# Ordering the edges of a four-layer graph network: edge loads ahead of x, tile numbers by rounding, three products per block of 125 edges, and scatters of 128 rows

### What is the reference?

```python
def _L0_gnn_ref(x, edge_index, W, att_src, att_dst, bias, gamma, beta):
    ...
    msg = h[src] * alpha[:, :, None]
    out = jax.ops.segment_sum(msg, dst, num_segments=n)
...
edge_index = jnp.stack([src, dst])
xn = _layernorm(x, axis=-1)
x = x + _L0_gnn_ref(xn, edge_index, ...) + _L0_mix_ref(xn[None], ...)[0]
x = x + _L0_ffn_ref(_layernorm(x, axis=-1)[None], ...)[0]
...
```

### What does the change do?

Five things change. The three edge loads are issued first and x after them, and nothing waits for x until the end of the preparation. The tile number of a node comes from one multiply-add and two additions of a large constant in place of 24 comparisons. The split of the bases into high and low parts is done per piece, in ScalarE (`high`) and VectorE (step 2 of `onehots`), into a tile `pX` that holds high part, low part and one-hot of each block side by side. One product of 175 columns replaces two selections and the same-target product; the product with the triangle is gone, and VectorE compares with 2 and multiplies by the triangle instead. ScalarE copies the selected bases out of PSUM in place of the Relu. Scatters cover 128 partitions: the last three write zeros to spare rows behind the table. The pieces are of the same size; a step of the loop is now two blocks, not four.

```diff
-    VAL = at(42000, NB, 6)
-    ADR = at(44400, NB, dt=I32)
+    VAL = at(42000, NB, 6, p=128)
+    ADR = at(44400, NB, p=128, dt=I32)
...
+    pSEL = [at(p0 + 4600 + 1000 * i, 20, 2 * T) for i in range(2)]
     pST = at(p0 + 6600, NB, T, dt=BF16)
-    pHI, pLO = at(p0 + 11600, NB, T, dt=BF16), at(p0 + 16600, NB, T, dt=BF16)
+    pX = [at(p0 + 11600 + 3500 * i, PB, 2 * T + P, dt=BF16) for i in range(2)]
...
+    SPARE = 128 - P
+    REC = dd("REC", [128 * KC + SPARE * NB, 6])
...
+        e.iota(ADR, pattern=[[SPARE, NB]], base=128 * KC - P, channel_multiplier=1).then_inc(*put("prep_g"))
...
+    def edges_sp(e):
+        e.dma_start(pDI, inp["dst"].rearrange("(p b) -> p b", b=NB)).then_inc(*land("edges", "p", "targets"))
         e.dma_start(pSI, inp["src"].rearrange("(p b) -> p b", b=NB)).then_inc(*land("edges"))
         e.dma_start(pW, inp["edge_weight"].rearrange("(p b) -> p b", b=NB)).then_inc(
             *land("edges", "p", "edges"))
+        e.dma_start(X, rows(inp["x"], P)).then_inc(*land("x", "x"))
+
+    def prep_sp(e):
...
         e.wait_ge(*of("p", "rows"))
-        e.wait_ge(*of("p", "split"))
+        e.wait_ge(*of("p", "count"))
         for i in range(NB // PB):
+            if i:
+                e.wait_ge(*of("p", "onehot", i - 1))
             if i > 1:
-                e.wait_ge(*of("p", "pairsmm", 10 * i - 11))
-            e.dma_start(pLR[i % 2], LROW[i * PB:(i + 1) * PB, :].partition_broadcast(P)).then_inc(*land("prep_b%d" % (i % 2)))
+                e.wait_ge(*of("p", "pairsmm", 20 * i - 21))
+            e.dma_start(pLR, LROW[i * PB:(i + 1) * PB, :].partition_broadcast(P)).then_inc(*land("prep_b"))
             e.dma_start(pTR[i % 2], TROW[i * PB:(i + 1) * PB, :].partition_broadcast(T)).then_inc(
-                *land("prep_b%d" % (i % 2), "p", "piece", i))
+                *land("prep_b", "p", "piece", i))
+        e.wait_ge(*of("x"))
...
         def ranks(n):
+            i, r = n // 20, n % 20
+            if r == 0 and i > 1:
+                e.wait_ge(*of("p", "rank", i - 2))
+            e.wait_ge(*of("p", "pairs", n))
+            for j in range(2):
+                ins = e.matmul(banks.aps[6 + i % 2][0:P, r * 2 + j:r * 2 + j + 1], pJK[n % 4][:, j, :], pONE, start=True,
+                               stop=True)
+            ins.then_inc(*put("prep_p", "p", "rankmm", n))
+
+        for n in range(NB // 2):
+            i, r = n // 20, n % 20
             if r == 0:
+                e.wait_ge(*of("p", "lo", i))
+            if n > 5:
+                e.wait_ge(*of("p", "picked", n - 6))
+            for j in range(2):
+                x, o = pX[i % 2][:, 2 * r + j, :], 175 * j
+                e.matmul(banks.aps[n % 6][0:P, o:o + 175], x[:, 2 * T:], x, start=True, stop=False)
+                ins = e.matmul(banks.aps[n % 6][0:P, o + 50:o + 175], pTR[i % 2][:, 2 * r + j, :], pTR[i % 2][:, 2 * r + j, :],
+                               start=False, stop=True)
             ins.then_inc(*put("prep_p", "p", "pairsmm", n))
+            if n > 1:
+                ranks(n - 2)
+        ranks(NB // 2 - 2)
+        ranks(NB // 2 - 1)
 
...
+        def high(i):
+
+            if i < NB // PB:
+                if i > 1:
+                    e.wait_ge(*of("p", "pairsmm", 20 * i - 21))
+                e.activation(pX[i % 2][:, :, 0:T].rearrange("p b t -> p t b"), pHB[:, :, i * PB:(i + 1) * PB], ACT.Copy
+                             ).then_inc(*put("prep_s", "p", "hi", i))
+
+        e.wait_ge(*of("p", "bases"))
+        high(0)
+        for n in range(NB // 2):
+            i, r = n // 20, n % 20
+            if r == 2:
+                high(i + 1)
+            e.wait_ge(*of("p", "pairs", n))
+            if n > 19 and r % 10 == 0:
+                e.wait_ge(*of("p", "chosen", n // 10 - 2))
+            e.activation(pSEL[n // 10 % 2][:, 2 * (n % 10):2 * (n % 10) + 2, :],
+                         banks.aps[n % 6][0:P, 0:350].rearrange("p (j c) -> p j c", c=175)[:, :, 0:2 * T], ACT.Copy
+                         ).then_inc(*put("prep_s", "p", "picked", n))
...
-        for val, t, l in ((VAL[:, :, 5], pT, pL), (VAL[:, :, 0], VAL[:, :, 4], VAL[:, :, 3])):
-            settle(e, e.tensor_scalar(t, val, 125.0, None, ALU.is_ge), "prep_v")
-            for j in range(2, T):
-                settle(e, e.scalar_tensor_tensor(out=t, in0=val, scalar=125.0 * j, in1=t, op0=ALU.is_ge, op1=ALU.add),
-                       "prep_v")
+        for c, src in ((5, pDI), (2, pW), (0, pSI)):
+            ins = e.tensor_copy(VAL[0:P, :, c], src)
+            ins.then_inc(*put("prep_v"))
+        e.wait_ge(*last("prep_v"))
+        for val, t, l in ((VAL[0:P, :, 5], pT, pL), (VAL[0:P, :, 0], VAL[0:P, :, 4], VAL[0:P, :, 3])):
+            settle(e, e.tensor_scalar(t, val, 0.008, -0.496, ALU.mult, ALU.add), "prep_v")
+            settle(e, e.tensor_scalar(t, t, MAGIC, None, ALU.add), "prep_v")
+            settle(e, e.tensor_scalar(t, t, MAGIC, None, ALU.subtract), "prep_v")
...
-        for t0 in range(0, T, 5):
-            q = pHB[:, t0:t0 + 5, 0:NB]
-            hi, lo = (v[:, :, t0:t0 + 5].rearrange("p b t -> p t b") for v in (pHI, pLO))
-            settle(e, e.tensor_scalar(pTMP, q, HUGE, None, ALU.add), "prep_v")
-            settle(e, e.tensor_scalar(hi, pTMP, HUGE, None, ALU.subtract), "prep_v")
-            settle(e, e.tensor_tensor(lo, q, hi, ALU.subtract), "prep_v", "p", "split")
...
+        def onehots(i, step):
+
             if i < NB // PB:
+                x = pX[i % 2]
+                if step == 0:
+                    e.wait_ge(*of("p", "piece", i))
+                    if i > 1:
+                        e.wait_ge(*of("p", "pairsmm", 20 * i - 21))
+                    e.tensor_scalar(x[:, :, 2 * T:], pLR, iotaP[0:P, :], None, ALU.is_equal).then_inc(
+                        *put("prep_v", "p", "onehot", i))
+                elif step == 1:
+                    e.tensor_scalar(pTR[i % 2], pTR[i % 2], iotaP[0:T, :], None, ALU.is_equal).then_inc(*put("prep_v"))
+                else:
+                    e.wait_ge(*of("p", "hi", i))
+                    e.tensor_tensor(x[:, :, T:2 * T].rearrange("p b t -> p t b"), pHB[:, :, i * PB:(i + 1) * PB],
+                                    x[:, :, 0:T].rearrange("p b t -> p t b"), ALU.subtract).then_inc(
+                        *put("prep_v", "p", "lo", i))
+
+        for step in range(3):
+            onehots(0, step)
+        for n in range(NB // 2):
+            i, r = n // 20, n % 20
+            if r in (4, 7, 12):
+                onehots(i + 1, (4, 7, 12).index(r))
+            e.wait_ge(*of("p", "pairsmm", n))
+            if n > 3:
+                e.wait_ge(*of("p", "rankmm", n - 4))
+            e.scalar_tensor_tensor(out=pJK[n % 4], in0=banks.aps[n % 6][0:P, 0:350].rearrange("p (j c) -> p j c", c=175)[
+                :, :, 2 * T:], scalar=2.0, in1=bcast(upper, 2), op0=ALU.is_ge, op1=ALU.mult).then_inc(
+                *put("prep_v", "p", "pairs", n))
+            if r % 10 == 9:
+                c = n // 10
+                sel = pSEL[c % 2].rearrange("p b (s t) -> p b s t", t=T)
+                e.wait_ge(*of("p", "picked", n))
+                settle(e, e.tensor_tensor(sel, sel, bcast(pST[:, c * 20:(c + 1) * 20, :], 2, 2), ALU.mult), "prep_v")
+                settle(e, e.tensor_reduce(pSLOT[:, c * 20:(c + 1) * 20], pSEL[c % 2], AX, ALU.add), "prep_v",
+                       "p", "chosen", c)
+            if r == 19:
+                bs = slice(i * PB, (i + 1) * PB)
+                s, c1 = pSLOT[:, bs], pC1[:, bs]
+                e.wait_ge(*of("p", "rankmm", n))
+                settle(e, e.tensor_tensor(s, s, banks.aps[6 + i % 2][0:P, 0:PB], ALU.add), "prep_v", "p", "rank", i)
...
-        consts_sp(e)
+        edges_sp(e)
```

More of the change, by code:

```diff
@@ L206, in consts_dve @@
         e.tensor_scalar(kslots, kj[:, 0:T], float(SLOTS), None, ALU.mult).then_inc(*put("const_v"))
-    def consts_sp(e):
-        e.dma_start(X, rows(inp["x"], P)).then_inc(*land("x", "x"))
-        e.wait_ge(*of("x"))
     def clear_sp(e):
@@ L1414, in program @@
     ROWS = KC // 4
-    HUGE = 3221225472.0
     eidx, edl, ew = at(Q0, KC, p=128, dt=I32), at(Q0 + 416, KC, p=128), at(Q0 + 832, KC, p=128)
@@ L1431, in program @@
     pT, pL, pW = at(p0 + 800, NB), at(p0 + 1200, NB), at(p0 + 1600, NB)
-    pONE = at(p0 + 2000, 1, dt=BF16)
-    pSLOT, pC1, pC2 = (at(p0 + 2400 + 400 * i, NB) for i in range(3))
-    pSLOT_K = at(p0 + 2800, KC, p=128)
+    pSLOT, pC1 = at(p0 + 2500, NB), at(p0 + 2900, NB)
+    pSLOT_K = at(p0 + 2500, KC, p=128)
     pCS, pNCH, pTOT, pUP, pBASE = (at(p0 + 3600 + 32 * i, T, p=128) for i in range(5))
-    pJK = [at(41300 + 250 * i, 4, 125, dt=BF16) for i in range(2)]
-    pNT, pIDB = at(p0 + 3928, 125, dt=BF16), at(p0 + 3992, 126, dt=BF16)
+    pONE = at(p0 + 3928, 1, dt=BF16)
     pROW = [at(p0 + 4056 + 250 * i, 4, 125, p=100, dt=BF16) for i in range(2)]
-    pTMP = at(p0 + 4600, 5, NB)
-    pSEL = at(p0 + 4600, 20, T)
```

(76 more changed lines are left out.)

### Where does the old version spend its time?

The page is one execution under the profiler, slowest core; times in us unless marked ns, Lnnn a source line. Parts: engine busy times, 40 slices in busy tenths (PEclk is TensorE's granted clock), DMA queues, the critical chain, the costliest instruction groups (busy, mean ns, idle before and its releaser), DMA issues. The chain is left out here.

```text
span 8952.7 us, 76412 instructions
## 1 busy us (share of the span) xinstructions
PE 6543.9 (73%) x23406; PEld 3753.4 (42%) x23406; DVE 4648.3 (52%) x10961; ACT 1002.3 (11%) x2285; POOL 3819.5 (43%) x3732
## 2 busy tenths in 40 slices
PE   2695687874858868848677967766777888886686
PEld 2474353334633333336443433345333322433575
DVE  8417446775235545552236477777354387355211
ACT  0111201111110010011122011112000000000121
POOL 0388304761517737705200037600376376574232
PEclk9998755656976666559885567677666999665898
DMA  0111122333613323326301114400233376332454
GB/s 24 35 39 11 39 103 73 105 91 93 178 50 105 105 61 105 105 58 168 83 13 58 76 51 108 97 17 6 79 105 85 119 210 188 92 105 63 161 161 131
DMA packets 335711, 796.84 MB, mean 89 GB/s; under 512 B 77773, under 2 KB 189364, under 8 KB 321146
## 3 DMA queue, kind: packets, MB, share of 16 engines
q0 software_dynamic: 202752, 490.97, 21.5%
q1 hardware_dynamic: 132563, 300.99, 9.8%
HBM read 714.20 MB, written 77.06 MB: 88 GB/s over the span
## 5 line engine op out<-in xcount | busy, mean ns | idle before, releaser
L1827 PE MATMUL bank<-arena 128*125 128x256 f32 (+3 forms) x5824 | 3038.4, 627 | 781.9 <-DMA arena<-TAB,arena 357.6
L1812 POOL DMA_INDIRECT arena<-TAB,arena x2080 | 1967.3, 946 | 1597.6 <-DMA TAB<-arena 962.6
L1827 PEld LDWEIGHTS bank<-arena 128*125 128x125 f32 x5824 | 1246.4, 264 | 2572.5 <-DVE arena L1845 842.3
L1865 DVE TENSOR_TENSOR arena<-bank,arena 125x256 f32 (+3 forms) x2912 | 1358.5, 467 | 1375.0 <-PE bank L1827 1231.7
L1812 POOL DMA_INDIRECT arena<-TABa,arena x832 | 808.4, 972 | 1630.9 <-SPq L138 1375.4
L1469 POOL DMA_INDIRECT REC<-arena x400 | 510.1, 1275 | 447.3 <-DVE arena L1667 326.0
L1845 DVE TENSOR_SCALAR arena<-arena 128x125 f32<-128x125 f32 x2080 | 674.3, 325 | 51.2 <-DMA TAB<-arena 51.1
L1111 PE MATMUL bank<-arena 128*128 128x256 f32 x2048 | 489.0, 395 | 138.1 <-DVE arena L1269 71.1
L1060 POOL DMA_INDIRECT SUM<-arena x192 | 307.0, 1599 | 628.6 <-DVE arena L1281 593.6
L1278 DVE TENSOR_TENSOR arena<-bank,arena 128x512 f32<-128x512 f32 x96 | 66.4, 692 | 928.6 <-PE bank L1125 928.6
L301 PE MATMUL bank<-arena 128*125 128x256 f32 (+2 forms) x1600 | 428.4, 425 | 160.3 <-issue 40.1
(11 more groups left out here) (466 smaller groups left out, 6504.7 us busy)
## 6 DMA issues: line engine op xcount, KB each, us to landing
arena<-L_ffn_pack SPq DMA_DIRECT2D x32, 2054.0 KB, 8.6
arena<-L_ffn_pack SPq DMA_DIRECT2D x64, 1026.0 KB, 5.6
arena<-TAB,arena POOLq DMA_INDIRECT x2080, 2.8
arena<-SLR SPq DMA_DIRECT2D x52, 500.0 KB
arena<-DLR SPq DMA_DIRECT2D x52, 500.0 KB
arena<-TABa,arena POOLq DMA_INDIRECT x832, 2.8
TAB<-arena SPq DMA_DIRECT2D x20, 625.0 KB
arena<-L_ffn_b SPq DMA_DIRECT2D x96, 128.0 KB, 5.5
```

Source lines behind the costliest of these rows:

```text
L1812: e.indirect_dma_start(out=m.G[k % RING][:, 0:m.width], out_offset=None, in_=m.table[:, :], in_offset=bass.IndirectOffsetOnAxis(ap=eidx[:, ...
L1827: e.matmul(ps[0:P, 0:m.full], m.S[k % SRING], m.G[k % RING], start=True, stop=True).then_inc(*put("pass_p", m.g, "summed", k))
L1865: e.tensor_tensor(o, banks.of(m.g, "added", k)[0:P, 0:m.full], o, ALU.add).then_inc(*put("pass_v", m.g, "added", k))
```

### How fast was the old version?

| | |
|---|---|
| time, median of 3 | 8950.22 us (8949.45 to 8956.14) |
| the profiled execution | 8954.41 us, span 8952.7 us |
| PE busy in the span | 6543.9 us (73%) |
| DVE (VectorE) busy | 4648.3 us (52%) |
| POOL (GpSimd) busy | 3819.5 us (43%) |
| ACT (ScalarE) busy | 1002.3 us (11%) |
| mean granted TensorE clock | 0.743 |

### What was predicted before the run?

The prediction took the serial chain up to the order stage as the bound, with scatters hidden; savings of 23 + 39 + 108 + 128 = 298 us led to 8655 us, range 8620 to 8720.

### Did it help?

Run time went down by 2.5%.

The changed kernel takes 8730.81 us (median of 8, 8726.38 to 8736.56) against 8949.84 us of the kernel before in the same measurement (8947.39 to 8956.80): ratio 0.9754, 95% interval 0.9743 to 0.9764. That is 219 us faster, 76 us slower than the predicted 8655 us and 11 us outside the range.

What follows compares the result with a forecast made beforehand.

Steps and rivals of the forecast that it cites:

- The front: Before the histogram: no wait for x, about 23 us saved; tile numbers in four operations instead of 24, 39 us saved.
- The wait for the padding store: Front of the kernel: the padding store shares the queues with x, perhaps 5 us more or less on the sum.
- The split: Ahead of the first piece: split pass and wait for pieces go, 117 us, about 9 us given back, so 108.
- The pieces: Ten pieces: each falls from 41.8 us to 29 us, as six products become three, saving 128 us.
- The sum: Front up to the order stage: 23 + 39 + 108 + 128 = 298 us saved.
- The scatters: GpSimd beside the chain: 128-row scatters last about 535 us, end near 700 and stay hidden; order stage near 752 us.
- My side case: GpSimd: scatters staying at 1.58 us each end near 799 us and leave a gain of 250 us: 8700 us.
- The way to end slower: GpSimd: 128-row scatters at 3.16 us each, order stage at 1430, kernel 9330 us; slower in all had chance 0.02.

### Why was the prediction wrong?

The direction and the chain were right; the time missed the range because one term, the saving in the pieces, was too large. (A piece is 40 of the 400 blocks for which TensorE, VectorE and ScalarE work out the slots of the edges; a block is 125 edges.)

What made the kernel faster, outright: the start of the order stage (it reads the ordered edges back, and up to it everything is one chain) moved from 1049.8 to 827.1 us, and the whole time by 219 us. The largest part, 117.6 us, is the pass that split the base slots of all edges into high and low parts on VectorE (103.6 us), with the wait for the first one-hot rows behind it (14.0 us). With only that pass put back into the changed kernel it took 8832.2 us in place of 8730.8. The rest is the front, 55.7 us with its new wait taken off, and the pieces, 48.5 us. That the pieces shorten because TensorE's six products per block, 426 columns, became three with 301 is read from the traces; no run put the old products back.

Point by point:

- The front (edge loads first, tile numbers by rounding). I gave it 23 and 39 us; the trace has 22.4 and 39.6. With both undone the kernel took 55.6 us longer. The wait for the padding store (which fills the table of records with empty ones) beside the load of x, which I had named as perhaps 5 us and not put into the sum, is 6.3 us.
- The split. I gave it 117 us, less 9 us for the work on the first piece. The 117.6 us went; the stretch from the first one-hot to the first addresses even fell, from 52.2 to 45.1 us.
- The pieces. This is the step that failed: "I take 29 us, saving 128 us." A piece fell from 41.2 to 36.6 us, and nine of them saved 41.3 us where the forecast has 115. Most of that, 68 us, is the 36.6 in place of 29 us; some 5 us is that I took 41.8 us for a piece before. The size of TensorE's own work was right: by columns I had 29.5 us, and it is busy 29.6 us a piece. What I took for granted is that a piece lasts as long as its busiest engine. VectorE has 21 us of work in a piece, but in a fixed order; in each of eight pieces it stood about 7 us for the load of the next one, and TensorE, which may run only two steps (of two blocks, 1.47 us each) ahead of VectorE's comparisons, stood 4.6 us behind it, 1.7 us behind VectorE's writing of the low parts (4.8 us), and 1.2 us at the end of the piece. With the local rows (the nodes' numbers within their tiles, from which the one-hots are made) loaded as soon as their buffer was free it was 32.1 us a piece and 8692.0 us in all; with TensorE allowed four steps ahead 32.3 us and 8694.0 us. Each edit alone takes away most of the same stop, and that the products alone set the pace is refuted. Both the load issued behind the last product of the piece that used its buffer, and the two-step distance, stand in the diff: I counted work where I should have traced the first wait of a piece. Even with both edits a piece took 31.0 us.
- The sum. For the split and all ten pieces I had 108 + 128 = 236 us, the trace has 117.6 + 7.2 + 41.3 = 166. These 70 us, the 6.3 us of the padding wait and a term of 1 us the other way make the 75 us between my sum of 298 us and the measured 222.7 us.
- The scatters (GpSimd writes one block of records at a time, now from 128 partitions and not 125, beside all this). I had them quicker by a fifth and hidden; both are so, 967 against 1187 ns at the median. But my room for them was too large: they take 592 us from first to last start, not 535; a scatter lasts 967 ns at the median but 1179 ns in the mean, and the longest, 7.1 us, lie beside long operations of VectorE. With 125 rows in the changed kernel the order stage began 15 us later and waited for them, and the kernel took 8741.9 us. So the 128 rows are worth 15 us at the order stage and 11 us in the time, with intervals that overlap, and that only because the rest had become so much quicker that GpSimd, before 60 us ahead, would have come last. With earlier loads and the four-step distance together the kernel took 8693.3 us, no less than with one: the scatters were the bound then, and VectorE waited 11.6 us for them. So by these runs 8655 us was out of reach even with shorter pieces, as long as the scatters stay as they are. My side case, scatters that stay at 1.58 us each and hold the gain to 250 us, was too cheap as well: 125 rows cost 1.66 us each in the changed kernel.
- The way to end slower, scatters of 128 rows at 3.16 us each, didn't come: they take 1.48 us each from start to start.

What stays open: what holds up single scatters in the pieces and beside small VectorE operations. The total is measured, not each cause. Whether the 7.2 us of the first piece come from its shorter products or from its missing wait wasn't taken apart.

### What carries over to other kernels?

A stage isn't as long as its busiest engine. Find, in each round of a loop, the first wait of an engine that executes in order, and compare its length with how far the next engine may run ahead; if the wait is longer, about the difference is added to every round, however idle the waiting engine is. Here 6.6 us of wait and 1.5 us of one-hots behind it stood against 2.9 us of look-ahead, and TensorE stopped for 4.6 us.

When a long chain beside a background stream is shortened, work out again when the stream ends: here 58 us of room were left after a gain of 219 us. Two further edits worth 39 and 37 us alone made 38 us together, since the stream had become the bound, and going back to three rows fewer in a scatter would have used up the room by itself.

### What did the runs show of the hardware?

DMAs with 125 partitions kept about five sixteenths of the DMA engines' time busy. The stretches of x's load before the change and of a piece's load after it (columns: busy us and count of each engine, granted clock of TensorE, DMA share, GB/s):

```profile
1.00:29.00 28.00, 0.00 (x0) 0.00 (x0) 0.62 (x5) 0.00 (x0) 3.37 (x25) 1.00 0.33 114
```

```profile
209.00:223.00 14.00, 9.89 (x40) 6.08 (x39) 5.60 (x15) 5.69 (x6) 10.68 (x11) 1.00 0.31 110
```

The share is 0.33 and 0.31 at 114 and 110 GB/s, and so the 1.5 MB of one piece (local rows and tile rows) take 14 us (issued at 208.65 us, used at 222.74 us). A DMA from 128 partitions is another matter: the padding store, 1.28 MB, landed in 4.4 us with x already loaded, and the stretch around it has a share of 0.78 and 324 GB/s.

```profile
36.00:40.00 4.00, 0.00 (x0) 0.00 (x0) 3.23 (x6) 0.00 (x0) 0.00 (x0) 1.00 0.78 324
```

The Trainium skill has the rule, in "DMA: Bandwidth & Descriptors", section "Why a DMA increments its semaphore by 16 and not by 1": the number of engines is the largest up to 16 that divides the slowest dimension of both patterns; for 125 that is 5, and 5/16 is 0.3125. The trace agrees for 125.

A scatter can be held for the whole length of a VectorE operation. Timelines of VectorE and GpSimd in the kernel after, the same stretch:

```profile
545.06 6.83 DVE L550 TENSOR_TENSOR arena<-arena 125x6400 f32<-125x6400 f32 x1 [0.62 <-SPq L2578]
...
551.92 6.83 DVE L553 TENSOR_TENSOR arena<-arena 125x6400 f32<-125x6400 f32 x1
```

```profile
545.64 7.08 POOL L1465 DMA_INDIRECT REC<-arena  x1 [0.30 <-issue]
...
553.03 6.55 POOL L1465 DMA_INDIRECT REC<-arena  x1 [0.30 <-issue]
```

Scatters that take 0.97 us took 7.08 and 6.55 us. Both VectorE operations have two inputs in SBUF. It isn't the length alone: beside a TENSOR_REDUCE of 6.82 us, which has one input, the scatters of the kernel with earlier loads and the four-step distance took 0.97 us each.

```profile
758.11 6.82 DVE L1976 TENSOR_REDUCE arena<-arena 125x100 f32<-125x6400 f32 x1
```

```profile
759.23 0.97 POOL L1465 DMA_INDIRECT REC<-arena  x1 [0.30 <-issue]
```

The Trainium skill has the rule in "SBUF — State Buffer", section "Who interferes with whom": an instruction of VectorE with two inputs in SBUF contends with one of GpSimd that reads SBUF. L550 is such an instruction, the row numbers of the scatter lie in SBUF, and the trace agrees in length.

TensorE's granted clock was 1.00, the level of 2.4 GHz, all through the pieces, before and after, so no part of the pieces' gain is the clock's. Two blocks, six products with 602 columns, took 1.47 us from start to start in the steady stretch, 2.4 ns a column with all that goes with it. Columns were the better measure of a product here, and not the count: they fell to 0.71 and the count to 0.50, and TensorE's 29.4 us for 20 steps are 0.71 of the 41.2 us before.

Writing bf16 with a step (neighbouring elements of the operation 25 or 175 elements apart in memory) was slow on both engines: VectorE takes 4.83 us for the 1000 elements of the low part, which also reads one input so, ScalarE 4.87 us for the 1000 of the high part, and the old split took 9.16 us for 2000 elements on VectorE against 2.24 us for the same 2000 written in float32 without a step. That makes 4.6 to 4.9 ns an element. The type alone doesn't do it: L1608 writes 10000 bf16 elements without a step in 10.56 us, 1.06 ns each.
